# Constant matmuls placed otherwise in the head of a decoder layer

## The edit

It alters four numbers of the tables. 58 constant matmuls are issued before TensorE's first step (none before), 45 instead of 25 ahead of the turn of `W_in`, 16 instead of none ahead of the first turn of group 0 of x, and none instead of 35 ahead of the first projection of group 0. All other steps, their order and their waits are the same.

```diff
-FIRST_HOT = 0
+FIRST_HOT = 58
 
 HOT = {'fold_w': [0],
- 'turn_w': [0, 12, 1, 25],
+ 'turn_w': [0, 12, 1, 45],
  'centre': [0],
- 'turn_x': [0, 8, 5, 0],
- 'proj': [35, 0, 0, 13],
+ 'turn_x': [16, 8, 5, 0],
+ 'proj': [0, 0, 0, 13],
```

## What the kernel has to compute

```python
x = x + attn(layernorm(x), Wq, bq, Wk, bk, Wv, bv)          # causal, softmax, D = 256
x = x + depool(rmsnorm(layernorm(x), g_res) @ W_in + b_in,  # plus a scanned patch row
               rmsnorm(ctx_2048, g_init), patch_lens)
x = x + ffn(layernorm(x))                                   # quantized GEMM, bf16 out
```

## Baseline

| | before |
|---|---|
| median of 3 runs | 221.67 us (221.56 to 221.79) |
| profiled execution: its time, its span | 224.13 us, 222.4 us |
| TensorE busy | 196.0 us (88%) |
| VectorE busy | 166.0 us (75%) |
| GpSimd busy | 136.0 us (61%) |
| ScalarE busy | 110.4 us (50%) |
| granted clock, mean | 0.971 |

### Its profile

How to read it: one execution, slowest core, us unless ns; L and a number is a source line. 1 busy time by engine, 2 the same in 40 slices (tenths; PEclk the granted TensorE clock), 3 DMA queues, 4 the chain that set the end, 5 groups by cost and what they waited for, 6 DMA issues and landing times.

```text
span 222.4 us, 4607 instructions
## 1 busy us (share of the span) xinstructions
PE 196.0 (88%) x1409; PEld 173.0 (78%) x1409; DVE 166.0 (75%) x526; ACT 110.4 (50%) x257; POOL 136.0 (61%) x247
## 2 busy tenths in 40 slices
PE   0699998599989899999999999999998999999621
PEld 0689797478879589899998789999877888899500
DVE  3335385586895888776969988878789989888782
ACT  2431679897653412446423555553527634674312
POOL 8320918999800114323759999388588888777752
PEclk9999999999999999999999999999999999999855
DMA  5999600000001231000100011001111010101001
GB/s 147 314 323 363 182 0 7 0 0 0 3 0 54 88 118 41 3 24 24 50 0 25 28 47 47 27 24 41 35 49 46 28 46 26 52 24 43 31 24 47
DMA packets 12001, 13.50 MB, mean 61 GB/s; under 512 B 2207, under 2 KB 9696, under 8 KB 11978
## 3 DMA queue, kind: packets, MB, share of 16 engines
q1 hardware_dynamic: 10058, 10.84, 15.5%
q0 software_dynamic: 832, 2.10, 2.8%
q10 hardware_dynamic: 1088, 0.27, 0.6%
HBM read 9.47 MB, written 3.74 MB: 59 GB/s over the span
## 4 chain that ended last, share of the span: by engine, by line
PE 64%; DVE 7%; ACT 7%; issue 6%; POOL 5%; ACTq 0%; POOLq 0%; DVEq 0%
PE S_B L806 8%; PE S_B L808 8%; PE S_B L807 8%; PE O_B L806 6%; PE T_B L909 6%; PE O_B L807 6%; PE O_B L808 6%; PE Q_B L956 2%; PE S_B L802 2%; PE Y_B L806 2%; PE Y_B L808 1%; PE Y_B L807 1%; PE Y_B L983 1%; PE Y_B L933 1%; PE T_B L870 1%
## 5 line engine op out<-in xcount | busy, mean ns | idle before, releaser
L806 PE MATMUL O_B<-V,PT_h 128*128 128x258 f32 x136 | 40.8, 300 | 0.5 <-DVE PT_l L1062 0.5
L807 PE MATMUL O_B<-V,PT_h 128*128 128x258 f32 x136 | 38.6, 284 | 0.0
L808 PE MATMUL O_B<-V,PT_l 128*128 128x258 f32 x136 | 38.2, 281 | 0.0
L536 POOL TENSOR_SCALAR ve<-mv 128x1 f32<-128x1 f32 (+1 forms) x34 | 6.5, 192 | 49.4 <-DVE mv L994 47.9
L735 ACT ACTIVATE PT_h<-T_B 128x512 fp32r<-128x512 f32 (+3 forms) x40 | 21.3, 532 | 29.1 <-PE T_B L909 29.0
L806 PE MATMUL S_B<-XT_h,GT_h 128*128 128x512 f32 (+3 forms) x80 | 31.2, 390 | 0.0
L753 ACT ACTIVATE SC<-SC,nmax 128x512 f32<-128x512 f32 (+3 forms) x40 | 24.7, 654 | 10.8 <-DVE top L1094 10.6
L808 PE MATMUL S_B<-XT_h,GT_l 128*128 128x512 f32 (+3 forms) x80 | 29.2, 365 | 0.0
L807 PE MATMUL S_B<-XT_l,GT_h 128*128 128x512 f32 (+3 forms) x80 | 29.1, 364 | 0.0
L1062 DVE TENSOR_TENSOR PT_l<-T_B,PT_h 128x512 fp32r<-128x512 f32 (+3 forms) x40 | 24.1, 602 | 6.3 <-ACT PT_h L735 5.9
L1086 DVE TENSOR_SCALAR_CACHE_REDUCE SC<-S_B,row_term 128x512 f32<-128x512 f32 (+3 forms) x40 | 26.3, 666 | 0.8 <-PE T_B L909 0.4
(11 more groups left out here) (191 smaller groups left out, 514.6 us busy)
## 6 DMA issues: line engine op xcount, KB each, us to landing
CT<-in_ctx_dram SPq DMA_DIRECT2D x12, 256.0 KB, 10.1
out_dram<-X SPq DMA_DIRECT2D x16, 128.0 KB, 1.7
X<-in_x_dram SPq DMA_DIRECT2D x3, 512.0 KB, 7.8
patch_table<-CT SPq DMA_DIRECT2D x13, 115.0 KB
X<-in_x_dram SPq DMA_DIRECT2D x4, 128.0 KB, 2.7
SC<-in_L_attn_Wq_dram ACTq DMA_DIRECT2D x1, 256.0 KB, 4.3
SC<-in_L_attn_Wk_dram SPq DMA_DIRECT2D x1, 256.0 KB, 4.6
SC<-in_L_attn_Wv_dram SPq DMA_DIRECT2D x1, 256.0 KB, 4.8
```

The costliest lines, as they stand in the source:

```text
L536: eng.tensor_scalar(ve[:, s], mv[:, s, 1], mul, add, ALU.mult, ALU.add).then_inc(ve_tail if in_tail(st) else ve_ready, 1)
L806: pe.matmul(ps, st_h, mv_h, start=first, stop=False)
L807: pe.matmul(ps, st_h, mv_l, start=False, stop=False)
L808: return pe.matmul(ps, st_l, mv_h, start=False, stop=last)
```

## Forecast, written ahead of the run

The head was taken as a chain of short TensorE products at the lower clock level; the fold starting 1.3 us earlier and another 1.3 us from its shortening give 2.6: 221.7 - 2.6 = 219.1 us, between 217.8 and 221.3.

## Timing with the edit

The edit saved 0.81% of the run time.

The changed kernel took 220.85 us (median of 18 runs, 220.08 to 222.33); the kernel before, run beside it, 221.87 us (median of 18, 221.45 to 223.70). The ratio is 0.9919 with a 95% interval of 0.9894 to 0.9944: faster, by about 1.8 us of 221.87 us. The two medians lie only 1.0 us apart, the two traces 4.1 us (spans of 222.4 and 218.3 us).

What follows compares the result with a forecast made beforehand.

Steps and rivals of the forecast that it cites:

- The clock rises among the 58, and they delay nothing: Before the first weights land at 7.35 us: 58 matmuls last 6.2 us at the lower level, longer than the 4.7 needed.
- The fold starts 1.3 us earlier and takes 1.3 us less: Head: with TensorE's durations halved, the fold starts at 15.7 us and its 3 us become 1.6.
- W_in's turn with the second bias products: Head, ahead of the fold: W_in's transposes and the second bias products at the higher level give back 1.1 us.
- the turn of x: Head, just ahead of the fold: at the higher level it gives back about half of its first part.
- W_in may arrive late and hold its turn: Behind the 45 constant matmuls, about 2.5 us: the arrival of W_in may hold its turn.
- Leaving out the 35 gives nothing more, since ScalarE is paced by the fold: Ahead of the first projection: TensorE is freed even earlier, but that exceeds what ScalarE, which idled 3.23 us, can use.
- From there everything shifts along to the end: Behind the head: TensorE is nearly always busy, so 2.6 us of gain should reach the end.
- 221.7 - 2.6: Whole kernel: the head's 2.6 us gain subtracted from 221.7 us gives 219.1 us.
- The rival: Clock falls back between 7 and 9 us; 45 and 16 add 3.8 us against 1.3; about 224 us; slower 0.12.

## Review

### Why the prediction was right in its direction and too high in its size

The change makes the kernel faster because TensorE's clock is up when the first weights land, near 7 us: the first 8 bias products then take 1.00 us instead of 1.83. The fold (the product of Wq and Wk; the steps behind it in the head came earlier as one piece with it) begins at 14.89 instead of 17.02 us and takes 1.24 us less. Only the 58 constant matmuls up front raise the clock so early. Alone, with the other three numbers as before, they gave a ratio of 0.9877 (0.9787 to 0.9968); the other three edits without them gave 1.0037 (1.0000 to 1.0075).

- **The clock rises among the 58, and they delay nothing.** Right, with one correction. They begin at 1.06 us and took 5.51 to 5.68 us in three of four traces, so the clock rose among them; in these three TensorE then idled 0.26 to 1.13 us until the first weights landed. In the first trace of the changed kernel they took 6.24 us, all at the lower level, and the clock rose just behind them, later than the 4.7 us of dense work that the prediction had read from the fold of the kernel before. It made little difference to the fold: 14.89 us there, 14.79 us in the second trace, with 5.68. In both the first products start by 7.13 us (7.35 us before); in the first trace they follow right behind the 58, and whether these held them up it does not show.

- **The fold starts 1.3 us earlier and takes 1.3 us less.** The second half was right: from the fold's first product to VectorE's split of it is 3.59 us before and 2.35 us after, 1.24 us less. The first half was too small against the first trace of the kernel before: 17.02 to 14.89 us is 2.13 us. By parts of the timeline: 0.22 from an earlier start of the first bias products (the weights land at a different moment in each execution), 0.83 from the first bias products, 0.11 from the constants (45 in less time than 25), 1.36 from the turn of W_in and the second bias products, 0.50 from the turn of x, and -0.89 for the 16 ahead of the turn of x. The prediction's terms for W_in's turn with the second bias products (1.1 us, less than half of what these took before) and for the turn of x (0.2 us is left for it in the 1.3) were too small. It had named that W_in may arrive late and hold its turn. With 45 constant matmuls ahead, that did not show; with 25 at the higher level it did, for 1.20 us.

- **Leaving out the 35 gives nothing more, since ScalarE is paced by the fold.** Right. The first turn of the next group of x comes 8.92 us behind the start of the fold in the changed kernel, without the 35, and with only the 58 added, where the 35 are still there. Leaving out only the 35 gave 1.0015 (0.9964 to 1.0067).

- **From there everything shifts along to the end.** Right. Against an execution of the kernel before at 221.95 us, a turn of x near 52 us comes 1.88 us earlier (53.00 to 51.12) and the span is 1.8 us shorter (220.1 to 218.3).

- **221.7 - 2.6.** This is the step that failed. It took the gain from the one trace at hand, of an execution of 224.13 us, and subtracted it from the median of 221.67 us, which gave 219.1 us; 220.85 us was measured. But that trace's head is not the head of the median. The kernel before has two: in three traces, of 223.3 to 224.1 us, the fold begins at 16.94 to 17.02 us and the clock rises among the 35 behind it; in two traces, of 221.8 and 222.0 us, the clock is up by 12.4 us and the fold begins at 15.51 us. Of 67 executions 35 took 220.9 to 222.2 us, 32 took 222.8 to 224.7 us. All five traced executions have the head of their cluster; if the others have it too, about half the executions already had 1.5 us of what the change gives. The head's gain is 3.3 to 3.4 us against the late ones and 1.8 to 1.9 us against the early ones. In both traces of the changed kernel the clock is up by 7.1 us. The three executions behind 221.67 us (221.56 to 221.79 us) all lie in the early cluster, and 221.67 less the 1.8 us that hold against it is 219.9 us; the two traced executions of the changed kernel took 220.08 and 219.96 us. That 220.85 us still lies between the stated 217.8 and 221.3 us is in part luck: the head's gain against the trace was put too low (2.6 instead of 3.4 us), and it was subtracted from a median that already held part of it.

- **What is still missing.** Of the 18 runs of the kernel before that were timed beside the changed one, 12 are of the early cluster and 6 of the late one. By the traces the mean gain would so be about (12 x 1.8 + 6 x 3.3) / 18 = 2.3 us, with 3.3 from the spans of 221.6 and 218.3 us. The means of the 18 runs each are 222.28 and 220.99 us, 1.3 us apart; the ratio says 1.8. Most of the rest is the changed kernel's own spread: its two traced executions are its fastest, the first of them 0.9 us below the mean. Others take up to 222.33 us, and these have the lower mean granted clock (0.964 to 0.966 above 221.5 us, 0.973 to 0.978 below 220.8 us). Whether they lose it in the head or in the tail was not seen: no trace is of such an execution.

- **The rival: the clock falls back between 7 and 9 us, and the time is about 224 us.** A fall back does occur in the head: with the 58 alone the granted clock was 0.81 over 8 to 10 us and 0.50 over the next 2, behind an idle wait of 1.13 us for the first weights and the one-column products, and the 25 constant matmuls took 0.096 us each, between the two levels; that execution still took 220.8 us, as the clock was up again for the fold. With the 58 and neither the 35 ahead of the projection nor the added 20 ahead of W_in's turn and 16 ahead of the turn of x, the granted clock was 0.58 over 12 to 14 us and 0.50 over the next 2, behind an idle wait of 1.20 us; that execution took 221.67 us where two others of the same kernel took 219.0 and 219.2 us. In the two traces of the whole change it did not occur. This suggests that the 20 and the 16 prevent it, but that is not shown: the kernel without them had a ratio of 0.9839 (0.9761 to 0.9917), no worse. The fastest execution with the 58 alone took 218.94 us, below all 20 of the whole change (219.96 us and more), so no run shows that the three other edits add anything to the 58.

That one and the same program changes its level at different moments is also what the Trainium skill says, in "TensorE: Matmul & The Clock Gate", "What's actually happening": the number of matmuls at the lower level varies between runs of one kernel with the phase of the clock's monitor at the kernel's start. The five traces of the kernel before agree with the variation (up by 12.4 us in two, among the 35 behind 19.7 us in three); that the phase is its cause, no run here shows.

### What to carry to other kernels

Before a gain read from a trace is subtracted from a median, see whether that trace is of a median execution: its own time (224.13 against 221.67 us here) told that it was not, and the list of all times shows clusters where a mean hides them. Constant matmuls in idle time that nothing waits for (here 1 to 7 us) cost next to nothing and raised TensorE's clock here for the work behind them. The same matmuls on the chain, ahead of a step whose data is there, cost their length (0.89 us for the 16), and the more so at the lower level (45 took 4.96 us, against 2.67 us).

### What the runs showed of the hardware

The granted clock can rise, fall and rise again within the first 20 us of one execution. In the kernel before at 221.95 us it was 1.00 over 12 to 14 us, 0.50 over 16 to 18 us, and 1.00 again from 19 us; over 14 to 16 us, where it fell, TensorE was busy 1.02 of the 2 us and idle for 0.98 us in one piece. An idle wait of that length does not settle it: in the changed kernel 0.97 us at the same place left the fold at the higher level (0.28 us a product, against 0.41). The profile's granted clock reads 1.00 ahead of the first change on record: before 7 us in the changed kernel it does so while 58 matmuls of 128 columns take 0.108 us each, against 0.059 us of the 45 behind them. In the first microseconds, durations tell the level better than that column.
